# Masking three quarters of the transposed score units on the exponentials instead of in PSUM

**Profiler page.** The page is one execution under the profiler, slowest core; times in us unless marked ns, Lnnn a source line. Parts: engine busy times, 40 slices in busy tenths (PEclk is TensorE's granted clock), DMA queues, the critical chain, the costliest instruction groups (busy, mean ns, idle before and its releaser), DMA issues.

```text
span 510.1 us, 9118 instructions
## 1 busy us (share of the span) xinstructions
PE 469.3 (92%) x3274; PEld 348.0 (68%) x3274; DVE 397.1 (78%) x1029; ACT 223.2 (44%) x477; POOL 279.9 (55%) x197
## 2 busy tenths in 40 slices
PE   0998999999998999998999999998999989899997
PEld 0997667667666877575676867576686865458765
DVE  4899787967899687878794777878765688875783
ACT  2732366355444344443434445353433335354440
POOL 5276817583729182765918191774917259230362
PEclk9999999999999999999999999999999999999999
DMA  8716214423452221404551220404352041602002
GB/s 242 264 35 154 63 43 125 118 50 85 129 129 74 69 58 28 98 8 98 174 174 48 56 69 24 103 1 95 118 149 57 5 97 25 166 22 105 1 1 82
DMA packets 31901, 43.90 MB, mean 86 GB/s; under 512 B 7408, under 2 KB 12400, under 8 KB 31856
## 3 DMA queue, kind: packets, MB, share of 16 engines
q1 hardware_dynamic: 26048, 36.36, 26.5%
q10 hardware_dynamic: 5808, 6.95, 5.0%
HBM read 13.80 MB, written 4.19 MB: 35 GB/s over the span
## 4 chain that ended last, share of the span: by engine, by line
PE 58%; DVE 26%; issue 5%; POOL 4%; ACT 4%; DMA 2%; ACTq 1%; SPq 0%; POOLq 0%; DVEq 0%
PE sp L515 6%; DVE sp L1306 6%; PE gp L485 5%; PE pv L559 5%; PE tp L539 5%; PE gp L486 5%; PE dn L559 5%; PE gp L487 5%; PE tp L534 3%; PE tp L500 2%; ACT prob L994 2%; DVE qkT_lo L1295 2%; PE sp L425 2%; DVE ln_st L1258 2%; PE sp L427 1%
## 5 line engine op out<-in xcount | busy, mean ns | idle before, releaser
L1306 DVE CUSTOM_DVE_ANT_0 sp<-sp,mask_q 128x128 f32<-128x128 f32 (+3 forms) x256 | 121.4, 511 | 41.0 <-PE sp L515 39.5
L994 ACT ACTIVATE prob<-tp 128x512 f32<-128x512 f32 x150 | 83.1, 601 | 69.4 <-PE tp L539 66.9
L485 PE MATMUL gp<-wqkv_hi,hT_hi 128*128 128x384 f32 x248 | 87.6, 353 | 3.2 <-DVE x L1380 1.3
L1710 POOL TENSOR_TENSOR ss<-ss,half_neg 128x32 f32<-128x32 f32 (+1 forms) x17 | 87.9, 5169 | 2.0 <-DVE ss L1547 1.7
L486 PE MATMUL gp<-wqkv_lo,hT_hi 128*128 128x384 f32 x248 | 83.8, 338 | 0.0
L487 PE MATMUL gp<-wqkv_hi,hT_lo 128*128 128x384 f32 x248 | 83.5, 337 | 0.0
L515 PE MATMUL sp<-k_stack,q_stack 96*128 96x128 f32 (+3 forms) x256 | 75.1, 348 | 7.8 <-DVE rowmax L1306 7.3
L1719 POOL TENSOR_TENSOR rot<-qk,rope_c 128x512 f32<-128x512 f32 x30 | 39.0, 1321 | 63.6 <-ACT qk L969 59.7
L539 PE MATMUL tp<-q_stack,k_stack 97*128 97x384 f32 (+2 forms) x240 | 67.7, 361 | 0.0
L969 ACT COPY qk<-gp 128x256 f32<-128x256 f32 x62 | 23.3, 375 | 83.0 <-PE gp L487 80.9
L515 PEld LDWEIGHTS sp<-k_stack,q_stack 96*128 96x128 f32 x256 | 43.5, 189 | 23.6 <-DVE rowmax L1306 22.0
(11 more groups left out here) (253 smaller groups left out, 892.4 us busy)
## 6 DMA issues: line engine op xcount, KB each, us to landing
q_stack<-qkT_hi SPq DMA_DIRECT2D x128, 64.0 KB, 2.0
k_stack<-qkT_hi SPq DMA_DIRECT2D x100, 64.0 KB, 2.0
q_stack<-qkT_lo SPq DMA_DIRECT2D x64, 64.0 KB, 2.0
out<-x SPq DMA_DIRECT2D x16, 256.0 KB, 2.1
k_stack<-qkT_lo SPq DMA_DIRECT2D x48, 64.0 KB, 2.0
x<-in_L_attn_x SPq DMA_DIRECT2D x3, 1024.0 KB, 5.2
xh<-in_L_attn_x ACTq DMA_DIRECT2D x2, 1024.0 KB, 5.7
k_stack<-qkT_hi ACTq DMA_DIRECT2D x28, 64.0 KB, 2.1
```

The costliest lines, as they stand in the source:

```text
L485: pe.matmul(dst, a_hi[:, i, :], w_hi[:, i], start=(i == 0), stop=False)
L994: act.activation(prob[:, v, :], tp[v % 2][:], ACT.Exp, scale=SM_SCALE).then_inc(s_exp, 1)
L1306: ins = dve.tensor_tensor_reduce(out=src, in0=src, in1=mask_q[:, N - w:N], scale=1.0, scalar=NEG, op0=ALU.add, op1=ALU.max, accum_out=m[:, ...
L1710: pool.tensor_tensor(dst, src, half_neg[:].to_broadcast([P, src.shape[-1]]), ALU.pow).then_inc(done, 1)
```

**Old kernel.**

| what | value |
|---|---|
| median time of 3 runs | 513.01 us |
| the profiled execution, its own time | 511.95 us |
| its span in the profile | 510.1 us |
| PE matmuls busy | 469.3 us, 92% |
| DVE busy | 397.1 us, 78% |
| ACT busy | 223.2 us, 44% |
| POOL busy | 279.9 us, 55% |
| chain that ended last | PE 58%, DVE 26%, issue 5%, POOL 4%, ACT 4% |
| mask products (line 534) | 150, 39.2 us busy, mean 261 ns |
| exponentials of the units (line 994) | 150, 83.1 us busy, mean 601 ns |
| PE idle between 100 and 430 us, ended by DVE's row maxima | 7.8 us |
| PE idle there, ended by an exponential of ACT | 6.2 us, 18 times |

**Reference program.**

```python
q = rmsnorm(q, q_gamma); k = rmsnorm(k, k_gamma)        # then rotary embedding on both
mask = (q_idx >= k_idx) & (q_idx - k_idx <= WINDOW)     # WINDOW 1024, so only the causal part acts
scores = jnp.einsum('bhqd,bhkd->bhqk', q, k) / np.sqrt(HD)
scores = jnp.where(mask[None, None, :, :], scores, NEG)
attn = jax.nn.softmax(scores, axis=-1)
out = jnp.einsum('bhqk,bhkd->bhqd', attn, v)
...
x = x + _L0_attn_ref(_layernorm(x, axis=-1), ...)
x = x + _L0_ffn_ref(_layernorm(x, axis=-1), L0_ffn_weight)
```

**Patch.** In steps 3 to 12, units 4 to 9 no longer open with a mask product; their first score product opens the bank instead. After ACT has taken the exponentials, POOL writes zero over the entries of later keys in `prob`, with three selections a step (each over four blocks of 128 by 128). The selections of step s - 1 stand early in POOL's part of step s; `attend` on units 4 to 9 waits for them.

```diff
+POOL_STEPS = range(3, 13)
+MASKED = 3
...
+                on_pool = s in POOL_STEPS and v >= HG
+                if not on_pool:
+                    n, step = len(ST_UNITS[v]), max(1, ST_UNITS[v][-1][2] // P)
+                    pe.matmul(bank[:].rearrange("p (a n) -> p a n", n=P)[:, 0:(n - 1) * step + 1:step, :],
+                              mask_q[:, N - P:N], ident_bf[:].unsqueeze(1).to_broadcast([P, n, P]), start=True,
+                              stop=False, skip_group_check=True)
+                for i, (j, kt, lo) in enumerate(ST_UNITS[v]):
                     width = N - kt * P
                     mm = pe.matmul(bank[:, lo:lo + width], k_st[:, j, kt * P:(kt + 1) * P],
-                                   q_st[:, j, kt * P:N], start=False, stop=True,
+                                   q_st[:, j, kt * P:N], start=(on_pool and i == 0), stop=True,
                                    skip_group_check=True)
                 mm.then_inc(s_T, 1)
 
             def attend(s, hg, units, need, first_chunk, last_chunk, sums=(False, True)):
 
                 pe.wait_ge(s_exp, NST * s + need)
+                if s in POOL_STEPS and not first_chunk and units[0] >= HG:
+                    pe.wait_ge(s_pmask, MASKED * (s - POOL_STEPS[0]) + (2 if need == 8 else MASKED))
...
+            def mask_prob(s):
+
+                diagonals = (prob[:, HG:2 * HG, 0:P], prob[:, HG:2 * HG, N - P:N],
+                             prob[:, 2 * HG:NST, :].rearrange("p u (h n) -> p (u h) n", h=2)[:, :, 0:P])
+                for i, block in enumerate(diagonals):
+                    pool.wait_ge(s_exp, NST * s + (2 * HG if i < 2 else NST))
+                    pool.affine_select(block, block, pattern=[[0, HG], [1, P]], compare_op=ALU.is_ge, fill=0.0,
+                                       base=0, channel_multiplier=-1).then_inc(s_pmask, 1)
...
-                    if hg == 0 and not last:
-                        ln_power(b + 1)
                     half = hg - ffn_from(last)
                     if half == 0 and not first:
                         ffn_power(b - 1)
+                    if s - 1 in POOL_STEPS:
+                        mask_prob(s - 1)
+                    if hg == 0 and not last:
+                        ln_power(b + 1)
```

More of the change, by code:

```diff
@@ L219, in build_program @@
         s_exp = sem("exp_done")
+        s_pmask = sem("prob_masked")
         s_pv = sem("pv_done")
```

**Estimate beforehand.** PE was taken as the limit, its matmuls filling 92% of the span. Of 6.0 us for 60 mask products, 4.0 us counted as real, less 0.5 us for waits, with POOL's selections costing nothing: 509.5 us, range 507.0 to 512.4 us.

**Effect.** The kernel now needs 0.65% more time.

| | median us | runs | mean granted clock of PE over the runs (1 is its full level) |
|---|---|---|---|
| before | 512.94 (512.35 to 513.67) | 8 | 0.999 in the profiled run |
| after | 516.62 (512.68 to 519.85) | 8 | 0.989 |

The ratio is 1.0065, with a 95% interval of 1.0037 to 1.0092: the kernel became slower by about two thirds of a per cent. (The ratios here are estimates given with their intervals, not quotients of two medians, which would be 1.0072.) The eight runs after lie much farther apart than the eight before, and their times go with PE's granted clock: the three runs at a mean clock of 0.993 to 0.996 took 512.68 to 514.33 us, the five at 0.982 to 0.990 took 516.30 to 519.85 us.

The account below looks back on a forecast made before the run.

Parts of the forecast that it names:

- Removed work shortens the path by its duration: PE's transposed units, steps 3 to 12: 60 mask products gone at 0.10 us each, 6.0 us if all were on the path.
- 40 of them as real: Four of six masks a step shorten the path, 4.0 us; in runs of three or four units ACT sets the pace.
- 0.5 us for later waits: Gain lost again where PE, now earlier, waits for DVE's row maxima or its normalised output: 0.5 us taken off.
- The size of the gain: Whole kernel: 4.0 us from mask products on the path, less 0.5 us for waits, giving 509.5 us.
- a third of its unit: Mask's share of a PE unit of 768 columns in three products, 0.35 us: estimated by columns at 0.10 us.
- GpSimd's part is free: POOL's three selections, about 3 us a step, fit its idle 6.6, 11.5 and 10.8 us; no later work waits.
- the way that the prediction named for a slower kernel: POOL selections of 2.5 us or more delay other work or slow DVE: about 516 us; chance of slower 0.10.

**Why the prediction was wrong.**

The main cause: without the mask products, PE's granted clock fell to half its level in some steps, and that took more than the shorter work gave. The mean clock was 0.989 over the eight runs of the changed kernel, and 1.000 over the 50 runs of the kernel before that were made beside the experiments. A straight line through the changed kernel's eight runs (time against mean clock, 0 to 1) gives 512.0 us at full clock and a slope of 375 us, so by this estimate a mean of 0.989 costs about 4 us; the median measured was 516.62 us, before 512.94. In the traced run the clock stood at 1.2 GHz from 128.4 to 138.7 us, and again, more shortly, near 157 and near 389 us, each time just behind units 0 to 5 of the ten units in which a step makes its transposed scores; in these steps the six follow each other without other work, and PE waited in them for ScalarE's exponentials. These steps (3, 4 and 12) of the traced run grew by 2.82, 0.31 and 1.37 us.

**Removed work shortens the path by its duration.** The prediction took 60 products of 0.10 us, counted 40 of them as real, took off 0.5 us for later waits and forecast 3.5 us of gain, so 509.5 us. This sum had no term for the clock, and that is the step that failed. It treated PE's work as a cost alone, while in these stretches it also held the clock. Two controlled kernels show it. With the masks of units 4 and 5 back, twenty products, and 40 still out, the kernel took 512.87 us at a mean clock of 0.998. With the change whole and eight useless 512-column products placed where PE waits for an exponential, in steps 3, 4, 8 and 12, it took 513.21 us at 0.998. Adding work to PE took 3.75 and 3.4 us off the time. The code of the kernel before gave a hint: it already issues two useless products behind unit 5 in steps 4, 8 and 12, by a function named `keep_warm`. The Trainium skill, in TensorE: Matmul & The Clock Gate, section "A second HAM failure mode: psum-queue depth-cycling", tells of a kernel in which PE, cycling through PSUM banks, idled briefly between groups of matmuls often enough for its clock to go up and down. By that rule these runs of units are the place to look, since they alternate between two banks with waits of 0.2 to 0.5 us; the trace agrees in the place. The waits alone are not the cause here: in step 3 the kernel before waited 0.33 and 0.21 us at the same two points, the changed one 0.34 and 0.20 us, and the kernel before kept its full clock.

**The size of the gain.** Taken by itself it was also too large. Of the 7.1 us between the forecast and the median measured, some 4.6 us are the clock and 2.5 us a gain forecast too large, by the straight line above (an estimate). In steps 5 to 11, at full clock, the traced gain was 1.25 us, 0.18 us a step where 0.40 less some waits (0.35 on average) was forecast. Two things are seen in the rows. Where units 6 to 9 follow each other without other work, ScalarE goes through its exponentials without a gap, and removing four products only made PE wait longer for it: 0.71 us in place of 0.52, and 2.39 us for the run in place of 2.33. And a removed product is not worth a third of its unit, the 0.10 us of the forecast: ahead of the value sums, two units of step 9 took 0.70 us in place of 0.80, so 0.05 us each. Units 8 and 9, where they stand behind other work, gave 0.12 us each (0.58 in place of 0.82 us in step 8). Ten steps at 0.18 us are 1.8 us, of which even an undisturbed clock would show little beside the scatter of a microsecond between runs: with the change in steps 5 to 11 alone the kernel took 512.64 us, ratio 0.9995 (0.9975 to 1.0015).

**GpSimd's part is free.** This held. Three selections took 1.8 us, less than the 3 us forecast, and fell into idle time; with the selections and their waits alone the kernel took 512.50 us, ratio 0.9983 (0.9967 to 0.9999). So the way that the prediction named for a slower kernel, selections of 2.5 us that push other work late or slow VectorE, was not the one that came. That its time, 516 us, lay near the measured 516.62 us was luck.

**What stays open.** With the products out and GpSimd's part out as well, the kernel took 513.77 us at a mean clock of 0.993: the falls need no selections. The changed kernel lost more (516.62 us, 0.989), but the two intervals overlap (1.0009 to 1.0053 and 1.0037 to 1.0092), so whether the selections make falls more frequent is not settled. Nor is it shown why one run has a fall in a step and the next has none, or what exactly PE lacked: no kernel had twenty masks back on other units than 4 and 5, so it is not shown that any twenty products would not do.

Of the 5.2 us between the two traced spans, 1.86 us lie behind step 12, where PE's products are the same. Most of it is two waits in the late part of step 14: 1.01 us for VectorE's low part of the activations, where it was 0.27 us before, and 0.75 us ahead of the next score products, where there was none. One or the other of these late waits, or a wait of 0.5 to 0.8 us for a DMA transfer at about the same place, stands in all six traces with mask products out and in neither of the two with all of them in. Two traces are too few to tell a second cost of the change from chance.

**What to carry to other kernels.**

Before a matmul is taken out, see whether it stands in a stretch where TensorE already waits for another engine: there its removal gains next to nothing (2.39 us for a run of four units, 2.33 us with the masks), and it may be what keeps the clock at its full level. Read the granted clock of every run, not of one: a wider spread of times that follows the clock is the sign. If the work is to go all the same, put a cheap product into the gap itself: eight of them there gave 513.21 us at a mean clock of 0.998, where four behind the run gave 514.82 us at 0.994. Place and number differ between these two kernels, and their intervals overlap (0.9986 to 1.0026 and 1.0011 to 1.0063), so that the place matters is likely, not shown; the one fall traced in the second kernel came before its added products had begun.

**What the runs showed that I had not expected.**

A stretch of half clock can last long: after waits of 0.34 and 0.20 us in step 3, PE stayed at 1.2 GHz for 10.3 us, though it was busy for 10.15 us of them. The two later stretches, near 157 and 389 us, were about a third as long; their steps grew by 0.31 and 1.37 us. At that level eight products of the value sums took 1.93 us in place of 1.07. Also, the cost of such a fall was less than the time spent in it suggests: half of 10.3 us would be 5.15 us, and step 3 grew by 2.82 us only. Part of the difference is that at full clock PE had waited within about the same stretch (8.75 us busy of 9.7); the rest was not traced.

A GpSimd selection over 512 elements of each partition took 0.64 us, a little over twice that over 128 elements (0.29 us), not four times.
